# A transformer block with adaptive layer norm: two constant products at the start of each attention period

## What was changed

From the seventh period to the last one of the 32 heads, each period now begins with products of the same two constants into the same slot, behind the same kind of wait; the seventh keeps its sixteen and the 25 after it have two each.

```diff
-    WARM_AT = 6
+    WARM_AT, DENSE, KEEP_DENSE = 6, 16, 2
...
             def pe_head(n):

-                if n == WARM_AT:
+                if WARM_AT <= n < HEADS:
                     pe.wait_ge(exp_done, NG * (n - 3) + SLOT_AFTER[0][1] + 1)
-                    for _ in range(16):
+                    for _ in range(DENSE if n == WARM_AT else KEEP_DENSE):
                         mm(st_slot[0][:, 0:CHUNK], minus1[:], wp_h[:, :, :].rearrange("p k n -> p (k n)")[:, 0:CHUNK], start=True, stop=True)
                 for s in range(TQ):
                     scores(n, s)
```

## What the kernel has to compute

```python
mod = silu(c) @ Wa + ba
sh_msa, sc_msa, g_msa, sh_mlp, sc_mlp, g_mlp = split(mod, 6, axis=1)
x = x + g_msa[:, None, :] * attn(ln(x) * (1 + sc_msa) + sh_msa)
x = x + g_mlp[:, None, :] * mlp(ln(x) * (1 + sc_mlp) + sh_mlp)

# attn(x), for each sequence and head
scores = q @ k.T / sqrt(18); scores[upper triangle above the diagonal] = -inf
ctx = softmax(scores) @ v
# then the heads side by side, ctx @ Wp + bp;  mlp(x) = silu(x @ W1 + b1) @ W2 + b2
```

## Where the time went without the edit

| | |
|---|---|
| median of 3 runs | 591.32 us |
| the profiled execution's own time | 588.82 us |
| its span in the profile | 587.1 us |
| TensorE busy | 508.2 us (87%) |
| VectorE busy | 348.0 us (59%) |
| ScalarE busy | 245.9 us (42%) |
| the chain that ended last, by engine | PE 77%, DVE 12%, issue 5% |
| row maxima of a period's scores, first to last period (start of their transposes) | 106.5 to 389.5 us |

### One profiled run, no edit

One profiled execution on the slowest core, in us unless ns is written; L12 is line 12 of the kernel. 1 busy time (PEld: TensorE's weight loads), 2 busy tenths in 40 slices (PEclk: granted clock), 3 DMA queues, 4 the chain that ended last, 5 costly groups with the idle time before them and its releaser, 6 DMA issues.

```text
span 587.1 us, 9550 instructions
## 1 busy us (share of the span) xinstructions
PE 508.2 (87%) x3512; PEld 352.7 (60%) x3512; DVE 348.0 (59%) x634; ACT 245.9 (42%) x367; POOL 184.4 (31%) x359
## 2 busy tenths in 40 slices
PE   1499999888988989888898888979787999999996
PEld 1488887455544544444444444443477897888885
DVE  4997323766476766767677676740579818354120
ACT  1344431054355554546555455565662333122120
POOL 0422200021122222222222221221384756557351
PEclk9989997555898987979889798895997999999999
DMA  8735453012121221212212122310200001010101
GB/s 235 182 131 193 161 181 104 2 32 62 32 57 37 63 61 34 63 32 63 56 39 63 38 56 62 118 29 1 92 0 2 0 1 42 1 40 1 42 0 41
DMA packets 20676, 35.95 MB, mean 61 GB/s; under 512 B 4399, under 2 KB 11635, under 8 KB 20630
## 3 DMA queue, kind: packets, MB, share of 16 engines
q1 hardware_dynamic: 18756, 33.20, 18.8%
q0 software_dynamic: 304, 1.33, 0.9%
q10 hardware_dynamic: 1570, 0.80, 0.6%
HBM read 23.10 MB, written 11.80 MB: 59 GB/s over the span
## 4 chain that ended last, share of the span: by engine, by line
PE 77%; DVE 12%; issue 5%; ACT 2%; DMA 1%; ACTq 1%; POOL 0%; POOLq 0%; DVEq 0%
PE ps L908 20%; PE ps L983 17%; PE ps L1031 14%; PE ps L1134 10%; DVE mneg L763 7%; PE ps L985 4%; PE ps L990 4%; PE ps L903 2%; PE ps L1041 1%; DMA c_t<-in_cond 1%; PE ps L887 1%; PE ps L1062 1%; PE ps L877 1%; PE ps L1135 1%; DVE xn L631 1%
## 5 line engine op out<-in xcount | busy, mean ns | idle before, releaser
L763 DVE TENSOR_REDUCE mneg<-ps 128x1 f32<-128x1024 f32 (+7 forms) x256 | 185.1, 751 | 98.9 <-PE ps L985 98.8
L530 ACT ACTIVATE pt<-ps 128x512 f32<-128x512 f32 (+1 forms) x192 | 149.5, 809 | 161.0 <-PE ps L990 160.8
L983 PE MATMUL ps<-k_st,q_st 54*128 54x512 f32 (+3 forms) x384 | 148.3, 454 | 36.9 <-DVE mneg L763 24.6
L412 POOL TENSOR_SCALAR_AFFINE_SELECT pt<-pt 128x128 f32<-128x128 f32 x256 | 69.4, 295 | 269.0 <-ACT pt L530 269.0
L983 PEld LDWEIGHTS ps<-k_st,q_st 54*128 54x128 f32 x384 | 73.1, 219 | 103.9 <-DVE mneg L763 83.7
L990 PE MATMUL ps<-q_st,k_st 56*128 56x512 f32 (+3 forms) x384 | 124.3, 436 | 3.5 <-ACT pt L530 3.5
L1031 PE MATMUL ps<-pt,v_sb 128*19 128x512 f32 (+3 forms) x768 | 86.9, 557 | 1.5 <-DVE ctx_sb L752 1.5
L985 PE MATMUL ps<-half_mask,half_id 64*128 64x128 bf16 x512 | 81.5, 246 | 0.0
L990 PEld LDWEIGHTS ps<-q_st,k_st 56*128 56x128 f32 x384 | 70.3, 218 | 13.9 <-ACT pt L530 9.2
L576 ACT ACTIVATE hs<-ps 128x512 f32<-128x512 f32 x36 | 21.6, 599 | 80.4 <-PE ps L908 74.1
L439 POOL TENSOR_TENSOR h_l<-hs,h_h 128x512 fp32r<-128x512 f32 x36 | 47.4, 1326 | 20.9 <-DVE h_h L842 20.9
(11 more groups left out here) (126 smaller groups left out, 730.1 us busy)
## 6 DMA issues: line engine op xcount, KB each, us to landing
q_st<-qk_scratch SPq DMA_DIRECT2D x96, 72.0 KB
k_st<-qk_scratch SPq DMA_DIRECT2D x96, 72.0 KB
qk_scratch<-qk_st SPq DMA_DIRECT2D x12, 512.0 KB, 2.8
x_sb<-in_x SPq DMA_DIRECT2D x4, 576.0 KB, 6.5
out<-x_sb SPq DMA_DIRECT2D x4, 576.0 KB, 3.0
qk_scratch<-qk_st SPq DMA_DIRECT2D x4, 384.0 KB, 3.3
wa_sb<-in_L_cond_Wa POOLq DMA_DIRECT2D x1, 1296.0 KB, 8.8
raw<-in_L_cond_W SPq DMA_DIRECT2D x1, 1296.0 KB
```

The costliest lines, as they stand in the source:

```text
L412: last = nc.gpsimd.affine_select(out=block, in_=block, compare_op=ALU.is_ge, fill=0.0, base=0, pattern=[[1, P]], channel_multiplier=-1)
L530: nc.scalar.activation(part_of(h, i)[:, at:at + GW[g]], slot_of(g)[:, 0:GW[g]], ACT.Exp, scale=SCALE).then_inc(exp_done, 1)
L763: nc.vector.tensor_reduce(mneg[:, n % 3, i:i + 1], src, axis=AX.X, op=ALU.max, negate=True).then_inc(max_used, 1)
L983: return mm(slot[:, c0:c1], stack(q_st, b)[0:SR, i * P:(i + 1) * P], stack(k_st, b)[0:SR, c0:c1], start=True, stop=c1 < (i + 1) * P)
```

## Expected

The prediction took TensorE to set the pace, busy 199.55 of 230 us. It summed 6 us added by the pairs and 5 us given back by the clock to 1 us more: 592 us, range 582 to 600 us.

## Timing with the edit

Run time went up by 1.8%.

The changed kernel takes 599.64 us (median of 4 runs, 597.04 to 602.08) against 590.73 us before: a ratio of 1.0178 (95% interval 1.0143 to 1.0213), 8.9 us slower. The profiled execution took 597.04 us, its span is 595.3 us, 8.2 us more than before.

A forecast was written before the change was run, and what follows sets the result against it.

The forecast's parts named there:

- forecast of no change: Whole kernel: 592 us, 1 us more; within 0.5% given 0.28, slower by over 0.5% 0.39, faster by over 0.5% 0.33.
- The cost of the products: In the 25 periods after the warm-up one: pairs take 11.7 us at full clock, half in waits, about 6 us added.
- The wait put in front of the pairs: At each period's start: the first transposed scores have this wait anyway, so nothing was counted for it.
- The price of the lower clock: From 160 to 390 us: 41 us at 1.2 GHz cost some 10 us, judged from one period of 10.46 us.
- the give-back: At the start of the next period, just after the clock's fall: pairs shorten the 1.2 GHz stretches by half, returning 5 us.
- the waits for VectorE too few to matter: Between 180 and 420 us: TensorE's 22 waits for VectorE's maxima, 16.9 us in all, too few to call VectorE the limit.

## Looking back

### Why the forecast of no change was wrong

**The main cause.** The kernel became 8.9 us slower because the pairs of products cost their own time, 5.7 us by the traces, and brought no clock back for it. TensorE spent 41 us of the attention at 1.2 GHz before and 41 us after, and after the change these 41 us cost about 3.8 us more, because more of them lie on work with no wait left to take up. Together that is the 9.45 us by which the attention periods grew.

**The cost of the products** was forecast as 11.7 us at the full clock, half of it in waits, about 6 us on the path. The time from one period to the next at equal clock, with and without a pair, gives 5.7 us. The half that was hidden is seen too: TensorE's half-microsecond waits at the start of 18 periods, 8.9 us, are gone. But the size was right by luck: the pairs were to fall into waits for VectorE's maxima, and these stayed (18.4 us before, 19.5 us after). Also not foreseen is how unevenly the cost falls: 0.52 us behind each turn-back, where TensorE comes straight from the eight transposes that end every fourth period and has no wait to fill, and 0.07 to 0.24 us in the other periods.

**The wait put in front of the pairs** was forecast to cost nothing. With products of 32 columns in the same place, behind the same wait, two of the four kinds of period kept the 7.93 and 7.80 us that they take at the full clock without a pair, and the period behind a turn-back took 9.39 us against 9.26 us. That held to about 0.1 us.

**The price of the lower clock** was forecast as 10 us for the 41 us. At the full clock the four kinds of period take 9.26, 8.50, 7.94 and 7.80 us without a pair, 33.50 us a set of four (the last of all is 0.45 us shorter). Six sets would take 200.5 us, and the kernel before needed 215.3 us: 14.8 us, or 0.36 us for each us. So there was more to win than was forecast. The forecast had read its price from one period of 10.46 us; 7.25 us of it were at 1.2 GHz and cost 1.96 us over the 8.50 us at the full clock, 0.27 us for each us. That is the cheap kind: there the slow scores only take up part of the wait for VectorE that TensorE has at the full clock. The Trainium skill, page "TensorE: Matmul & The Clock Gate", section "Terms", puts the penalty at the throttled time by the share of the clock that is missing, which as an estimate makes 20.5 us of 41 us; the measured 14.8 us lies below it.

**The step that failed** is the give-back: a pair just behind the clock's fall was to halve the stretches at 1.2 GHz, for 5 us. Nothing was given back. First, the clock was to fall behind the light end of a period and its transposes. Before the change only three of the eight stretches began at such a turn-back, 24 of the 41 us; the other five began on weighted values, where no pair follows. Second, at the turn-back the stretch did become short, 3.4 us in every set, where those three had been 6.8 to 10.2 us long. (That the pairs shortened it is not shown: with pairs in the nineteen other periods alone, three of the six sets had the same two stretches of 3.4 us.) But with the clock up again the row scores behind the turn-back ran ahead of VectorE's maxima. TensorE waited 0.81 and 0.49 us and was busy for 2.35 of the next 3.40 us, and the clock fell a second time, now onto the weighted values, whose eight products then took 1.92 us where eight take 1.05 us at the full clock. The forecast had called the waits for VectorE too few to matter; at the full clock they come to 1.3 us in this one place.

With the pairs, six sets at the full clock would have taken 205.9 us (200.5 us and the pairs' own time in them) and took 224.6 us: 18.7 us for the same 41 us, 0.46 us for each us. Before, the three long stretches ran on through the scores behind the turn-back, used up most of that wait (0.46 us of it was left), and cost 0.27 to 0.33 us for each us. Two other sets already had two stretches of 3.4 us, and paid 0.46 us for each us. The Trainium skill, page "TensorE: Matmul & The Clock Gate", section "HAM oscillation — how this bites in real kernels", describes a kernel whose TensorE waits for a DMA in every tile and falls back to the lower clock each time. The trace agrees in the repetition, with two falls in every set of 37.5 us; its waits are mostly for VectorE, and none is longer than 0.9 us.

**What else the runs rule out.** That two products are too few and more would hold the clock: with four, TensorE spent 85 us at 1.2 GHz and the kernel took 623.91 us. That the slowdown is an accident of where the kernel's periods start: with eight more products in the warm-up the kernel with pairs is 6.7 us slower than the one without (599.02 against 592.36 us), and from the second set of four periods on each shows its own repeating pattern again. The split into 5.7 and 3.8 us, and the 41 us after the change, rest on single traces, and the 8.9 us does not. Two of the changed kernel's four runs took 602 us, at a mean clock of 0.89 and 0.88 over the whole kernel where the traced one had 0.90, which points to a larger share of the clock in them. In other variants the clock's share was larger than the products': pairs of 32 columns, with no time of their own to speak of, still took 598.44 us, with 65 us at 1.2 GHz. What was not tried is filling the waits at the light end of the fourth period itself, ahead of the clock's fall.

### What to carry to other kernels

Products that only keep TensorE busy cost little where TensorE waits (here 0.07 to 0.24 us a pair) and their full time where it doesn't (0.52 us), so compare intervals of equal clock with and without them before counting on a gain. Before counting on a clock raised after a light stretch, see whether the work behind it can keep TensorE busy at that speed: here TensorE waited for VectorE there, and the clock fell again, onto work with no wait in it. Count a lower clock by what lies in it: here a microsecond of it cost 0.27 us where it took up a wait and 0.46 us where it lay in two short stretches on full work.

### What the runs showed of the hardware

More filler made the clock worse, in one traced run each: two products a period left 41 us at 1.2 GHz, four raised it to 85 us. A loop with a light part can settle into a repeating pattern with the clock: with the pairs, five sets in a row were 36.8 to 37.5 us long and slow in the same two places, and after a start displaced by eight products the pattern came back from the second set on. And a change that adds almost no work (50 products of 32 columns) spread the times from 590.94 to 599.79 us, when the kernel before, in the same comparison, stayed within 589.64 to 591.28 us.
